# Moving the segment search's indirect reads into the next block of a one-core language-model tower

## The chip, the cores and the metric

One core of one Trainium2 chip runs the whole program. The metric is the device time of one execution in microseconds. Three runs of the kernel before are given, and one further execution was taken by the hardware profiler; all spans and starts below are of that one.

## The reference, cut to what matters

The reference is a tower of two layers over 8 sentences of 1024 tokens with 64 features: a token embedding, an attention over 255 named words, a graph step over 262144 edges with four heads whose results choose experts, then a causal attention and a second set of experts. Two things matter here.

The graph step sums over the edges that arrive at each node:

```python
e = jax.nn.leaky_relu(a_src[src] + a_dst[dst], negative_slope=0.2)
e_max = jax.ops.segment_max(e, dst, num_segments=M)
ee = jnp.exp(e - e_max[dst])
denom = jax.ops.segment_sum(ee, dst, num_segments=M)
```

The kernel sorts the edges by their destination, so it needs for each of 8192 nodes where its run of edges starts and ends in the sorted list. The other thing is the first layer's attention, whose values depend on the words alone (256 of them), so that the kernel computes them once for each word and weighs them by how often each word occurs in a sentence:

```python
a = jax.nn.softmax(a, axis=1)
bb = jnp.einsum('bsdh,bshw->bdhw', a, vg)
bsum = jnp.sum(bout, axis=2)
y = bsum * jax.nn.sigmoid(1.702 * bsum)
```

## The kernel before, in words

`build_tower` runs stages one after the other. Each stage is a block with one program for each engine; the engines meet at the block's end, so nothing of the next block starts before the slowest engine and its waits are through. Within a block engines pass data on by counting semaphores; `Done` is a counter of VectorE's own steps.

The stages around the change are, in order: `sort_edges` (sorts the edges, while TensorE and ScalarE fill the word distances), `lay_codes`, `find_segments`, `word_values`, then `clear_semaphores` (SP clears every semaphore used since the last clearing, 92 of them here) and `kind_table`.

`find_segments` (L862) writes the sorted destinations to DRAM as 4096 rows of 64 (`sorted_dst`, L903), fills `start_rows` with zeros (L910, four DMAs of 1 MB from a zeroed tile), and finds for each of 128 x 64 nodes which row of 64 its run begins in: TensorE counts the partitions and blocks that lie before the node (L923, L924), VectorE turns the counts into a block number (L970 to L980). GpSimd then reads that row for each node: 64 indirect DMAs, each of 128 rows of 256 bytes, into the tile `got`, which lies in the memory of `node_i` (L897). VectorE waits for all 64, compares them with the node's own number (L987, 4096 columns), adds up (L989), makes the start (L991), SP shifts one column by one partition (L914), and VectorE makes the end, the flag for nodes without edges, and two integer tiles (L997 to L1003). These two are read in `send_nodes` and `finish_graph`, much later.

`word_values` (L369) starts with GpSimd clearing half of `e` twice (L394) and ScalarE taking exponentials of the word distances (L400). VectorE counts how often each word occurs in each sentence, 4 x 8 instructions over 1024 columns with two SBUF inputs, the words and the mask `chosen` (L450), and multiplies the counts into the values (L457, 16 instructions, two SBUF inputs). TensorE makes 16 denominators (L413) and then 16 head sums, two halves of the words by eight heads, each of eight matmul passes of 512 columns into one of two PSUM tiles (L424). For each of the 16, VectorE takes the product with the inverse denominator (L471, its input from PSUM) and adds it to the total (L475). TensorE waits with sum n until the product of sum n - 2 is read. A gate, a transposition and an output projection follow (L478 to L493).

The graph's last stage, `finish_graph`, also issues 64 indirect reads from GpSimd (L1829), there beside VectorE's work, among it eight products of two SBUF inputs, `one_hot` (L1927).

The waits on which the order of the work around the change hangs are these:

```python
pool.wait_ge(blocks_ready, 1)          # find_segments, GpSimd, ahead of the 64 reads
pool.wait_ge(kept, 16)
dve.wait_ge(got_in, 16 * TILES)        # find_segments, VectorE, L986
sp.wait_ge(start_ready, 1)             # find_segments, SP, ahead of the shifted column
sp.wait_ge(filled, 1 + 16 * GH)        # find_segments, SP, at the end
if n >= 2:
    pe.wait_ge(num_read, n - 1)        # word_values, TensorE, ahead of head sum n
```

Of the kernel before, what the change touches and what calls it, by code (L numbers as in the profile page):

```python
# [5 lines left out]
F32 = mybir.dt.float32  # L6
BF16 = mybir.dt.bfloat16
I32 = mybir.dt.int32
# [3 lines left out]
AX = mybir.AxisListType  # L12

P = 128
BATCH, SEQ, D = 8, 1024, 64
NODES = BATCH * SEQ
TILES = NODES // P
# [12 lines left out]
class Stage(ExitStack):  # L30
# [9 lines left out]
    def sb(self, name, shape, dt=F32):  # L40
        return self.enter_context(self.nc.sbuf_tensor(self.tag + name, shape, dt))
# [327 lines left out]
def word_values(nc, c, w, tab_h, tab_x, t, words, chosen, chosen_table, plain_table):  # L369

    HALF, BLOCKS, PAIRS = t.HALF, t.BLOCKS, t.PAIRS
    with Stage(nc, c) as ctx:
# [16 lines left out]
        with nc.Block() as block:  # L389

            @block.gpsimd
            def _(pool):
                for h in range(2):
                    nc.gpsimd.memset(e[(1 - h) * HALF:(2 - h) * HALF, h], 0.0).then_inc(cleared, 1)  # L394

# [48 lines left out]
            def _(dve):  # L444
# [15 lines left out]
                done.add(v.memset(total[:, :], 0.0))  # L460
                done.add(v.memset(mixed_t[D:D + 1, :, :, :], 1.0))
# [6 lines left out]
                for dh in range(2):  # L468
                    for head in range(HEADS0):
# [5 lines left out]
                        done.add(v.tensor_tensor(total[:, dh], total[:, dh], part[:, n % 2], ALU.add))  # L475
                        n += 1
# [385 lines left out]
def find_segments(nc, c, sorted_keys, sorted_dst, start_rows, not_first, minus_low, has_none, start_i, end_i, empty):  # L862

    with Stage(nc, c) as ctx:
# [3 lines left out]
        previous, zero_fill = sb("previous", [P, 1]), sb("zero_fill", [P, COLS])  # L868
        node_i = sb("node_i", [P, TILES, P], I32)
        mine_i, mine = sb("mine_i", [P, TILES], I32), sb("mine", [P, TILES])  # L870
# [4 lines left out]
        less, found = sb("less", [P, TILES, BLOCKS]), sb("found", [P, TILES])  # L875
        block_i = sb("block_i", [P, TILES], I32)
        got = node_i[:, 0:TILES // 2, :].rearrange("p t n -> p (t n)").bitcast(F32).rearrange("p (t n) -> p t n", n=BLOCK)
        valid, total, after = sb("valid", [P, 1]), sb("total", [P, 1]), sb("after", [P, TILES])
        start, count = sb("start", [P, TILES]), sb("count", [P, TILES])
        lead_ps = [ctx.ps(f"lead_ps{j}", [P, 16, BLOCKS]) for j in range(TILES // 16)]  # L880
        which_ps, total_ps = ctx.ps("which_ps", [P, TILES]), ctx.ps("total_ps", [P, 1])
        names, filled, step, dst_ready, part_ready, shifted, kept, below_ready, matched, blocks_ready, start_ready, next_in = (
            ctx.sem(s) for s in ("names", "filled", "step", "dst_ready", "part_ready", "shifted", "kept", "below_ready", "matched",
                                 "blocks_ready", "start_ready", "next_in"))
        got_in = ctx.pool_sem("got_in")

        with nc.Block() as block:

            @block.gpsimd
            def _(pool):  # L890
# [3 lines left out]
                pool.wait_ge(blocks_ready, 1)  # L894
                pool.wait_ge(kept, 16)
                for t in range(TILES):
                    nc.gpsimd.indirect_dma_start(got[:, t], None, sorted_dst,  # L897
                                                 bass.IndirectOffsetOnAxis(ap=block_i[:, t:t + 1], axis=0)).then_inc(got_in, 16)

            @block.sync  # L900
            def _(sp):
                sp.wait_ge(dst_ready, 1)
                sp.dma_start(sorted_dst.rearrange("(p b) n -> p (b n)", p=P), dst[:, :]).then_inc(kept, 16)  # L903
# [8 lines left out]
                sp.wait_ge(start_ready, 1)  # L912
                with nc.allow_non_contiguous_dma(reason="one column"):
                    sp.dma_start(after[0:P - 1, TILES - 1:TILES], start[1:P, 0:1]).then_inc(next_in, 16)  # L914
# [14 lines left out]
            def _(dve):  # L929
# [46 lines left out]
                done.add(v.tensor_scalar(start[:, :], which_ps[:, :], -1.0, float(BLOCKS), ALU.add, ALU.mult))  # L976
# [1398 lines left out]
```

## Time and profile before

| what | value |
|---|---|
| runs (us) | 3343.44, 3347.77, 3348.16 |
| median (us) | 3347.77 |
| profiled execution (us) | 3346.45 |
| its span, first to last instruction (us) | 3344.5 |
| granted TensorE clock, mean of the span | 0.823 |

A line of the timeline gives the start in us from the span's start, the duration in us, the engine, the line of the kernel, the operation, the output and its inputs with their shapes, and in brackets how long the engine had been idle before it and what ended that. A line of a tile's view gives the minimum, median and maximum duration of one instruction in ns and the first and last start. PEclk is the granted TensorE clock, 1.00 for 2.4 GHz and 0.50 for 1.2 GHz. POOL is GpSimd, DVE is VectorE, ACT is ScalarE, PE is TensorE, SP is SyncE.

### The profile page before, as it was taken

Reading aid. Unit: us, or ns where it says so; the run is one execution under the profiler, and the core shown is the slowest. Engines: PE = TensorE matmul, PEld = TensorE weight load, DVE = VectorE, ACT = ScalarE, POOL = GpSimd, SP = SyncE. Lnnn points to the kernel's source line nnn. Section 1 sums busy time; section 2 is a strip of 40 time slices with the busy share of each in tenths; the row PEclk is TensorE's granted clock in tenths of the full one; section 3 lists DMA queues with packets and bytes.
Section 4 is the critical chain, followed back from the end, with each engine's and each line's share of the span. In section 5 each row is a group of like instructions: output and inputs, shape, how many; then the busy total and the mean of one; then the engine's idle time right before and its main releaser. Section 6 shows DMA issues by size and latency. Waiting matters only on the chain. (4 is left out here: it accounts for less than half of the span.)

```text
span 3344.5 us, 63916 instructions
## 1 busy us (share of the span) xinstructions
PE 2313.0 (69%) x25783; PEld 1820.2 (54%) x25783; DVE 2393.8 (72%) x4731; ACT 803.6 (24%) x1592; POOL 449.7 (13%) x546
## 2 busy tenths in 40 slices
PE   2888993777603865206888888888854295999568
PEld 1455683666503423206888888888854173433446
DVE  3788899888707474126999999999981555365468
ACT  0343693666501013000000000000001142133333
POOL 0000000000170000340001010010107050000036
PEclk9999996888755876558999999999975696599579
DMA  2999400000110000112222222222211100000000
GB/s 79 286 297 289 148 1 0 1 1 1 68 26 1 0 0 0 26 51 82 88 94 103 92 107 92 90 107 88 107 57 10 30 0 1 0 0 0 0 8 25
DMA packets 78192, 205.49 MB, mean 61 GB/s; under 512 B 22534, under 2 KB 40326, under 8 KB 74632
## 3 DMA queue, kind: packets, MB, share of 16 engines
q1 hardware_dynamic: 69640, 176.07, 16.6%
q10 hardware_dynamic: 2304, 25.17, 1.8%
q0 software_dynamic: 6144, 3.03, 0.6%
q8 instruction: 45, 0.74, 0.1%
q14 instruction: 59, 0.48, 0.0%
HBM read 168.14 MB, written 36.04 MB: 61 GB/s over the span
## 5 line engine op out<-in xcount | busy, mean ns | idle before, releaser
L1655 PE MATMUL s_row_ps<-s_table,s_hot 128*128 128x96 bf16 x18432 | 834.5, 210 | 132.7 <-DVE s_hot L1697 132.7
L1655 PEld LDWEIGHTS s_row_ps<-s_table,s_hot 128*128 128x128 bf16 x18432 | 826.3, 101 | 140.8 <-issue 138.9
L263 PE MATMUL s_dist_ps<-s_gap,s_pick 128*128 128x256 f32 x2048 | 492.4, 392 | 15.6 <-ACT s_gap L279 15.5
L279 ACT ACTIVATE s_gap<-s_query,s_negkey 128x256 f32<-128x256 f32 x1024 | 428.2, 503 | 115.2 <-PE s_dist_ps L263 110.5
L263 PEld LDWEIGHTS s_dist_ps<-s_gap,s_pick 128*128 128x128 f32 x2048 | 383.9, 193 | 121.3 <-ACT s_gap L279 45.7
L1709 DVE COPY_PREDICATED s_got<-s_masks,s_row_ps 128x128 f32<-128x128 uint8 x1536 | 316.2, 293 | 25.5 <-PE s_row_ps L1655 21.8
L1697 DVE TENSOR_SCALAR s_hot<-s_code,s_code_name 128x2048 bf16<-128x2048 f16 x384 | 328.7, 911 | 5.5 <-DMA s_code<-code_row 5.5
L1683 ACT ACTIVATE s_weight<-s_ex 128x1024 f32<-128x1024 f32 x16 | 16.9, 1058 | 946.8 <-DVEq L1743 946.8
L1290 PE MATMUL s_hid_ps<-s_x_t,s_w_sb 128*128 (+1 forms) x256 | 137.9, 627 | 118.1 <-DVE s_x_t L1340 118.1
L1672 POOL TENSOR_TENSOR s_product<-s_got,s_att 128x2048 f32<-128x2048 f32 x16 | 78.5, 4906 | 934.9 <-DVE s_got L1709 934.9
L1302 PEld LDWEIGHTS s_y_ps<-s_w_sb,s_hid 128*128 128x128 f32 x1024 | 132.7, 191 | 61.0 <-issue 54.7
L664 DVE SCALAR_TENSOR_TENSOR s_kept<-s_hi,s_half_p,s_row_ps 128x1024 f16<-128x1024 uint8 x128 | 163.0, 1274 | 1.1 <-PE s_row_ps L682 1.1
L1354 POOL TENSOR_TENSOR s_y<-s_y,s_gates 128x256 f32<-128x256 f32 (+1 forms) x128 | 105.3, 827 | 299.2 <-DVE s_y L1332 298.2
L1302 PE MATMUL s_y_ps<-s_w_sb,s_hid 128*128 128x64 f32 (+1 forms) x1024 | 132.2, 273 | 0.8 <-DVE s_y L1332 0.8
L657 DVE TENSOR_SCALAR s_hot<-s_lo,part_f 128x2048 f16<-128x2048 f16 x128 | 96.3, 753 | 48.2 <-DMA s_lo<-lo_row 45.4
L413 PE MATMUL s_den_ps<-s_count,s_e 128*128 128x8 f32 x128 | 27.4, 361 | 142.4 <-DVEq L454 142.4
L1332 DVE TENSOR_TENSOR s_y<-s_y_ps,s_b_sb 128x256 f32<-128x256 f32 (+1 forms) x128 | 70.6, 556 | 77.1 <-PE s_y_ps L1302 73.5
L682 PE MATMUL s_row_ps<-s_hot,s_table 128*64 128x512 f16 x512 | 81.8, 399 | 55.3 <-DVE s_hot L657 53.9
L891 POOL IOTA s_node_i<- 128x8192 int32 x1 | 7.2, 7163 | 827.3 <-POOLq L1570 827.3
L1325 ACT ACTIVATE s_hid<-s_hid_ps,s_b_sb 128x512 f32<-128x512 f32 x128 | 87.9, 687 | 123.2 <-PE s_hid_ps L1290 123.0
L747 DVE TENSOR_TENSOR s_sorted_keys<-s_cols 128x512 f32<-128x512 f32 x150 | 103.4, 689 | 18.2 <-ACT s_cols L852 18.0
L1438 POOL DMA_INDIRECT start_rows<-s_heads,s_start_i x64 | 62.9, 983 | 377.5 <-DVE s_heads L1428 358.4
(431 smaller groups left out, 3130.3 us busy)
## 6 DMA issues: line engine op xcount, KB each, us to landing
s_lo<-lo_row SPq DMA_DIRECT2D x128, 512.0 KB, 5.7
s_code<-code_row SPq DMA_DIRECT2D x128, 512.0 KB, 3.6
slot_rows<-s_rows ACTq DMA_DIRECT2D x16, 1536.0 KB, 5.4
s_hi<-hi_row SPq DMA_DIRECT2D x256, 64.0 KB, 4.3
s_words_i<-in_tokens SPq DMA_DIRECT2D x1, 4096.0 KB, 12.0
start_rows<-s_zero_fill SPq DMA_DIRECT2D x4, 1024.0 KB, 7.7
s_rows<-start_rows SPq DMA_DIRECT2D x1, 4096.0 KB, 12.7
x_rows<-s_x_t SPq DMA_DIRECT2D x1, 2048.0 KB, 11.8
```

What stands on the lines that cost most here:

```text
L263: nc.tensor.matmul(self.dist_ps[row % 2][:, :], self.pick[:, HALF - 1 - u:3 * HALF - 1 - u], self.gap[:, n % self.AHEAD], start=False, sto ...
L279: self.nc.scalar.activation(self.gap[:, n % self.AHEAD], self.query[:, row // 4], ACT.Relu, bias=self.negkey[:, n:n + 1]).then_inc(self.ga ...
L657: v.tensor_scalar(hot[:, g % 2], lo[:, g % 4], c.part_f[:, 0:1], None, ALU.is_equal).then_inc(hot_ready, 1)
L664: v.scalar_tensor_tensor(kept[:, g % 2], hi[:, g % 4], half_p[:, 0:1], row_ps[g % 2][:, :], ALU.is_equal, ALU.mult).then_inc(kept_ready, 1)
L747: done.add(v.tensor_tensor(new[0], low, high, low_op))
L1290: nc.tensor.matmul(hid_ps[e][:, :, :], w1_sb[:, e], x_t[:, bass.ds(first, T4)], start=True, stop=True).then_inc(hid_done, 1)
L1302: end = nc.tensor.matmul(y_ps[k % 2][:, :, :].rearrange("p e d -> p (e d)")[:, e * width:(e + 1) * width], hid[:, half, e, k], w2_sb[:, e] ...
L1325: nc.scalar.activation(hid[:, half, e], hid_ps[e][:, :, :], ACT.Gelu, bias=b1_sb[:, e:e + 1]).then_inc(hid_read, 1)
L1354: nc.gpsimd.tensor_tensor(y[:, k % 4], y[:, k % 4], gates[:, bass.ds(i * N + k, 1)].squeeze(1).unsqueeze(2).to_broadcast([P, E, D]), ALU.m ...
L1655: last = nc.tensor.matmul(row_ps[half][:, k, 0:SLOTS * GF], hot[:, half, m, k * P:(k + 1) * P], table[:, s, m].rearrange("p k f -> p (k f) ...
L1697: v.tensor_scalar(hot[:, g % 2, m], code[:, g % 4], code_name[:, m:m + 1], None, ALU.is_equal).then_inc(hot_ready, 1)
L1709: last = v.copy_predicated(got[:, b % 2, at + s * HC:at + (s + 1) * HC], masks[:, k, g * GC + s * HC:g * GC + (s + 1) * HC].unsqueeze(2).t ...
```

## The change

The tiles that the search's last part needs move into a new class `Bounds`, made in the enclosing stage, so that they live on through `word_values`. `find_segments` ends with the block numbers and the total. In `word_values` GpSimd issues the 64 reads behind its two clears, SP has the shifted column, and VectorE does the rest in steps, one behind the addition of each head sum from the fifth on. The comparison and the reduction are halved (2048 columns each). `got` has memory of its own, of which `find_segments` uses one half for `less` and the other for `zero_fill`; `part`, `gate` and `mixed_t` of `word_values` now lie in the memory of the gaps and the distances, and the clear of a row of `mixed_t` waits for the exponentials. The diff, cut:

```diff
 def word_values(..., bounds):
-        total, part = sb("total", [P, 2, BATCH, D]), sb("part", [P, 2, BATCH, D])
-        gate = sb("gate", [P, 2, BATCH, D])
-        mixed_t = sb("mixed_t", [D + 1, 2, BATCH, P])
+        total = sb("total", [P, 2, BATCH, D])
+        gate, part = (t.gap[:, 4 * j:4 * j + 4].rearrange("p (d a) (b e) -> p d (a b) e", d=2, e=D) for j in range(2))
+        mixed_t = t.dist[0:D + 1, 0:BATCH].rearrange("p (d a) (b n) -> p d (a b) n", d=2, n=P)
...
                     nc.gpsimd.memset(e[(1 - h) * HALF:(2 - h) * HALF, h], 0.0).then_inc(cleared, 1)
+                bounds.gather(pool)
+
+            @block.sync
+            def _(sp):
+                bounds.shift(sp)
...
                 done.add(v.memset(total[:, :], 0.0))
+                dve.wait_ge(e_ready, 2)
                 done.add(v.memset(mixed_t[D:D + 1, :, :, :], 1.0))
...
                         done.add(v.tensor_tensor(total[:, dh], total[:, dh], part[:, n % 2], ALU.add))
+                        if n >= 4:
+                            bounds.bound_step(dve, n - 4)
                         n += 1
...
+class Bounds:
...
+    def gather(self, pool):
+        for t in range(TILES):
+            self.nc.gpsimd.indirect_dma_start(self.got[:, t], None, self.sorted_dst,
+                                              bass.IndirectOffsetOnAxis(ap=self.block_i[:, t:t + 1], axis=0)).then_inc(self.got_in, 16)
+
+    def shift(self, sp):
+        sp.wait_ge(self.start_ready, 1)
+        with self.nc.allow_non_contiguous_dma(reason="one column"):
+            sp.dma_start(self.after[0:P - 1, TILES - 1:TILES], self.start[1:P, 0:1]).then_inc(self.next_in, 16)
+
+    def bound_step(self, dve, n):
+        v, got, half = self.nc.vector, self.got, slice(0, TILES // 2)
+        if n == 0:
+            dve.wait_ge(self.got_in, 16 * TILES)
+            v.tensor_copy(self.after[:, TILES - 1:TILES], self.total[:, :]).then_inc(self.ended, 1)
+        if n in (0, 1):
+            half = slice(n * TILES // 2, (n + 1) * TILES // 2)
+            v.tensor_tensor(got[:, half], got[:, half], self.mine[:, half].unsqueeze(2).to_broadcast([P, TILES // 2, BLOCK]),
+                            ALU.is_lt).then_inc(self.counted, 1)
+        elif n in (2, 3):
+            half = slice((n - 2) * TILES // 2, (n - 1) * TILES // 2)
+            dve.wait_ge(self.counted, n - 1)
+            v.tensor_reduce(self.count[:, half], got[:, half], AX.X, ALU.add).then_inc(self.counted, 1)
+        elif n == 4:
...
+            v.scalar_tensor_tensor(self.start[:, :], self.found[:, :], float(BLOCK), self.count[:, :], ALU.mult, ALU.add).then_inc(self.start_ready, 1)
+        elif n == 5:
...
+        elif n == 8:
+            dve.wait_ge(self.next_in, 16)
...
+        elif n == 10:
+            dve.wait_ge(self.ended, 5)
+            v.tensor_copy(self.end_i[:, :], self.after[:, :])
+            v.tensor_copy(self.start_i[:, :], self.start[:, :])
...
-def find_segments(nc, c, sorted_keys, sorted_dst, start_rows, not_first, minus_low, has_none, start_i, end_i, empty):
+def find_segments(nc, c, sorted_keys, bounds, start_rows, not_first, minus_low, has_none):
...
-                pool.wait_ge(blocks_ready, 1)
-                pool.wait_ge(kept, 16)
-                for t in range(TILES):
-                    nc.gpsimd.indirect_dma_start(got[:, t], None, sorted_dst,
-                                                 bass.IndirectOffsetOnAxis(ap=block_i[:, t:t + 1], axis=0)).then_inc(got_in, 16)
...
-                dve.wait_ge(got_in, 16 * TILES)
-                done.add(v.tensor_tensor(got[:, :, :], got[:, :, :], mine[:, :].unsqueeze(2).to_broadcast([P, TILES, BLOCK]), ALU.is_lt))
...
-                v.tensor_copy(start_i[:, :], start[:, :])
+                v.tensor_copy(bounds.total[:, :], total_ps[:, :])
```

## Rows read from the trace of the kernel before

**Rows 1.** The page's first part: busy us (share of the span) x instructions.

```profile
PE 2313.0 (69%) x25783; PEld 1820.2 (54%) x25783; DVE 2393.8 (72%) x4731; ACT 803.6 (24%) x1592; POOL 449.7 (13%) x546
```

**Rows 2.** Windows: from:to, us, PE, PEld, DVE, ACT, POOL busy, PEclk, DMA share, GB/s.

```profile
924.40:1005.90 81.50, 0.00 (x0) 0.00 (x0) 0.15 (x1) 0.00 (x0) 60.58 (x64) 0.50 0.12 26
...
1018.60:1061.40 42.80, 0.00 (x0) 0.01 (x1) 41.43 (x65) 8.51 (x3) 7.01 (x2) 0.50 0.00 0
1061.40:1088.70 27.30, 27.28 (x128) 27.30 (x129) 12.35 (x18) 0.00 (x0) 0.00 (x0) 0.50 0.00 1
1088.70:1147.90 59.20, 57.73 (x129) 25.17 (x129) 23.36 (x34) 0.00 (x0) 0.00 (x0) 0.96 0.00 0
```

**Rows 3.** Timeline of VectorE in the segment search.

```profile
913.38 2.29 DVE L961 TENSOR_TENSOR s_not_first<-s_dst 128x2047 bf16<-128x2047 f32 x1
...
921.19 2.29 DVE L973 TENSOR_REDUCE s_found<-s_less 128x64 f32<-128x2048 f32 x1
...
924.12 0.19 DVE L980 CAST s_block_i<-s_found 128x64 int32<-128x64 f32 x1
924.24 0.15 DVE L982 COPY s_total<-s_total_ps 128x1 f32<-128x1 f32 x1
...
1005.92 4.42 DVE L987 TENSOR_TENSOR s_node_i<-s_node_i,s_mine 128x4096 f32<-128x4096 f32 x1 [81.35 <-DMA s_node_i<-sorted_dst,s_block_i]
...
1017.48 0.23 DVE L997 TENSOR_TENSOR s_no_edges<-s_after,s_start 128x64 f32<-128x64 f32 x1 [2.08 <-DMA s_after<-s_start]
...
1018.21 0.20 DVE L1003 CAST s_start_i<-s_start 128x64 int32<-128x64 f32 x1
```

**Rows 4.** The view of the tile that the 64 reads fill.

```profile
L897 POOL DMA_INDIRECT s_node_i<-sorted_dst,s_block_i x64: 940/944/1141, 924.6 to 1003.4; - x64
...
  issue: 19.2, 63
...
DMA to landing us min/median/max: 2.3/2.4/2.6
```

**Rows 5.** Timeline at the start of the word values: clears, first and last count, weights.

```profile
1018.66 7.06 POOL L394 MEMSET s_e<- 64x4096 f32 x2 [14.27 <-SPq L389]
...
1018.72 1.28 DVE L450 SCALAR_TENSOR_TENSOR s_match<-s_words,s_block_word,s_chosen 128x1024 f32<-128x1024 bf16 x1 [0.32 <-PEq L887]
...
1059.92 1.28 DVE L450 SCALAR_TENSOR_TENSOR s_match<-s_words,s_block_word,s_chosen 128x1024 f32<-128x1024 bf16 x1
...
1061.36 9.72 DVE L457 TENSOR_TENSOR s_weighed<-s_count,s_value 128x512 f32<-128x512 f32 x16
```

**Rows 6.** Timeline at the fifth head sum: its product, its addition, the sixth's product.

```profile
1108.70 0.69 DVE L471 TENSOR_TENSOR s_part<-s_num_ps,s_inv 128x512 f32<-128x512 f32 x1 [2.02 <-PE s_num_ps L424]
...
1109.42 0.69 DVE L475 TENSOR_TENSOR s_total<-s_total,s_part 128x512 f32<-128x512 f32 x1
...
1112.13 0.69 DVE L471 TENSOR_TENSOR s_part<-s_num_ps,s_inv 128x512 f32<-128x512 f32 x1 [2.02 <-PE s_num_ps L424]
```

**Rows 7.** Timeline of the graph's last stage: indirect reads beside two-input products.

```profile
2514.94 2.36 DVE L1927 TENSOR_TENSOR s_one_hot<-s_carry,iota_b 128x1024 bf16<-128x1024 bf16 x2 [0.21 <-issue]
2515.02 1.96 POOL L1829 DMA_INDIRECT s_mine<-slot_rows,s_end_i  x1 [0.30 <-issue]
...
2518.53 0.95 POOL L1829 DMA_INDIRECT s_mine<-slot_rows,s_end_i  x1 [0.30 <-issue]
...
2518.65 1.23 DVE L1927 TENSOR_TENSOR s_one_hot<-s_carry,iota_b 128x1024 bf16<-128x1024 bf16 x1 [1.35 <-PEq L1851]
...
2524.35 1.22 DVE L1927 TENSOR_TENSOR s_one_hot<-s_carry,iota_b 128x1024 bf16<-128x1024 bf16 x1 [4.47 <-PEq L1851]
...
2524.78 1.61 POOL L1829 DMA_INDIRECT s_mine<-slot_rows,s_end_i  x1 [0.30 <-issue]
```

**Rows 8.** DMA traffic from 905 to 925, in 40 slices of 0.5 us.

```profile
GB/s 262 492 311 492 360 180 0 1 10 84 444 362 427 459 328 508 377 426 442 344 508 360 426 442 360 492 360 410 426 360 98 16 16 16 0 0 0 0 0 0
```

**Rows 9.** Timeline: VectorE's first instruction behind the clearing of 92 semaphores.

```profile
1176.33 0.23 DVE L1521 COPY s_feats<-s_plain_table 128x128 f32<-128x128 f32 x1 [6.32 <-PEq L58]
```

More of the change, by code:

```diff
@@ L366, in _, with word_values @@
                 nc.scalar.mul(t.negkey[:, :], key[:, :, :].rearrange("p a u -> p (a u)"), -1.0)
-def word_values(nc, c, w, tab_h, tab_x, t, words, chosen, chosen_table, plain_table):
+def word_values(nc, c, w, tab_h, tab_x, t, words, chosen, chosen_table, plain_table, bounds):
     HALF, BLOCKS, PAIRS = t.HALF, t.BLOCKS, t.PAIRS
@@ L874, in find_segments @@
         ones_b = sb("ones_b", [P, 1], BF16)
[L875 to L879, printed above, removed]
+        less = bounds.got[:, 0:TILES // 2].rearrange("p t (two b) -> p (t two) b", two=2)
+        found, block_i = bounds.found, bounds.block_i
+        valid, which = sb("valid", [P, 1]), sb("which", [P, TILES])
         lead_ps = [ctx.ps(f"lead_ps{j}", [P, 16, BLOCKS]) for j in range(TILES // 16)]
         which_ps, total_ps = ctx.ps("which_ps", [P, TILES]), ctx.ps("total_ps", [P, 1])
[L882 to L885, printed above, removed]
+        names, filled, step, dst_ready, part_ready, shifted, kept, below_ready, matched = (
+            ctx.sem(s) for s in ("names", "filled", "step", "dst_ready", "part_ready", "shifted", "kept", "below_ready", "matched"))
         with nc.Block() as block:
@@ L975, in _ @@
                 done.add(v.tensor_scalar(found[:, :], found[:, :], -1.0, 0.0, ALU.add, ALU.max))
[L976 removed]
+                done.add(v.tensor_scalar(which[:, :], which_ps[:, :], -1.0, float(BLOCKS), ALU.add, ALU.mult))
                 done.wait(dve)
[L978 removed]
+                done.add(v.tensor_tensor(found[:, :], found[:, :], which[:, :], ALU.add))
                 done.wait(dve)
[L980 removed]
+                v.tensor_copy(block_i[:, :], found[:, :])
                 dve.wait_ge(matched, 2)
[L982 to L1003 removed]
+                v.tensor_copy(bounds.total[:, :], total_ps[:, :])
 def load_words(nc, c, w, words, chosen):
@@ L2264, in build_tower @@
                 with Stage(nc, c) as u:
+                    bounds = Bounds(nc, u, sorted_dst, start_i, end_i, no_edges)
                     wt = WordTiles(nc, u)
@@ L2273, in build_tower @@
                         lay_codes(nc, c, sorted_keys, code_row, masks)
-                        find_segments(nc, c, sorted_keys, sorted_dst, start_rows, not_first, minus_low, has_none, start_i, end_i, no_edges)
-                    word_values(nc, c, w, tab_h, tab_x, wt, words, chosen, chosen_table, plain_table)
+                        find_segments(nc, c, sorted_keys, bounds, start_rows, not_first, minus_low, has_none)
+                    word_values(nc, c, w, tab_h, tab_x, wt, words, chosen, chosen_table, plain_table, bounds)
                 clear_semaphores(nc, c)
```

49 lines of the change are left out of this document (23 added, 26 removed).

## The prediction

> **What bounds the kernel now.** I read the page first: no engine is busy for the whole span, VectorE leads with 72% [rows 1], so the kernel is a row of stages and each stage has a bound of its own. Then the busy time by windows around the change [rows 2]. In the first window, 81.5 us long, GpSimd alone works (60.58 us) while TensorE, VectorE and ScalarE stand; in the three that follow it is VectorE (counting the words), then TensorE (denominators), then TensorE again (head sums), and GpSimd is empty but for 7.01 us. Then VectorE's timeline [rows 3]: the block numbers are cast at 924.12, the total is copied at 924.24, and the comparison that needs the 64 fetched blocks starts at 1005.92 after 81.35 us of idling on that DMA. The last step ends at 1018.21 + 0.20 = 1018.41. All of it lies on the path, because the block ends in a barrier of all engines. Last the gathers themselves: 64 of them, first at 924.6, last at 1003.4 [rows 4], so one each 78.8 / 63 = 1.25 us, 0.94 us of work and 0.30 us to the next; the last lands 1005.92 - 1003.4 = 2.5 us after its start. Their bound is GpSimd's pace of issue, not the transfers.
>
> **What comes off the path.** After the change the segment search ends with the copy of the total, at 924.24 + 0.15 = 924.39, instead of 1018.41: 94.02 us. The zero fill of the score rows, on SP's queue, can't hold the barrier up: its traffic ends at slice 31 of half-microsecond slices from 905, so at 920 [rows 8]. The gather no longer waits by itself for the sorted rows; the barrier behind SP's wait does that, and their store was issued before the fill.
>
> **What goes in beside other work.** From here times of the word values are those of before minus 94.02; the first count starts at 1018.72 - 94.02 = 924.70 [rows 5].
>
> GpSimd: its two clears come first, 7.06 us [rows 5], to 931.7; then 64 gathers. Alone they take 63 x 1.25 + 2.5 = 81.3 us, so all have landed at 1013.1. They don't run alone. Until 1059.92 + 1.28 - 94.02 = 967.2 VectorE counts, 32 instructions with two inputs in SBUF, one each (1059.92 - 1018.72) / 31 = 1.33 us; then 16 products for the weights, also of two SBUF inputs, 9.72 / 16 = 0.61 us each, to 977.1. What such an instruction does to a gather is seen in the graph's last stage [rows 7]: a gather takes 0.94 us, but one that began inside a 1.22 us product of two SBUF inputs (2524.35 to 2525.57) took 1.61 and ended 0.82 after it. At 2515.02 one took 1.96: 0.81 after the first of two such products back to back, during the second. So a gather's early step waits for VectorE's instruction to end, gets in between two of them, and then needs 0.82 + 0.30 + about 0.1 us until the next one asks. Beside the counts that is one gather for each count, 1.33 us: (967.2 - 931.9) / 1.33 = 26.5. Beside the weights it is one for each three, 1.81 us: 9.8 / 1.81 = 5.4. So 32 are issued by 977.1; 31 more intervals of 1.25 put the last at 1015.9, landing at 1018.4. The additions to the total (0.69 us, two SBUF inputs [rows 6]) meet some: I add 0.6. Landed: 1019.0. The ends are 1013.1 (no hindrance) and, if they don't get in at all before 977.1, 977.1 + 81.3 = 1058.4. I take 1019.0, for the rows show gathers getting in.
>
> The Trainium skill, page "SBUF — State Buffer", section "Who interferes with whom", says that a Vector instruction with two SBUF inputs contends with a GpSimd instruction that reads SBUF. By that rule the gather, which reads its block numbers there, waits as [rows 7] show; without it all would have landed at 1013.1 and the sum below would lose its last term.
>
> VectorE: the new wait stands in its queue behind the fifth head's addition, 1109.42 + 0.69 - 94.02 = 1016.1 [rows 6]. So it waits 1019.0 - 1016.1 = 2.9 us. Queued behind it are the products of heads six to sixteen, for which TensorE waits (two PSUM buffers), and ScalarE's exponential after them. The steps put between the sums: a copy (0.15), two comparisons and two reductions over half of the old 4096 columns. Of 2048 columns such an instruction took 2.29 and 2.29 us [rows 3]. VectorE idles 2.02 us before each product [rows 6], a period of 1112.13 - 1108.70 = 3.43. So the sixth product is 2.9 + 0.15 + 2.29 - 2.02 = 3.3 late, and three more steps add 0.27 each: 4.1. TensorE starts a sum when the product two before it is read, which leaves 3.43 - 0.69 = 2.7 of room. It loses 4.1 - 2.7 = 1.4, with one semaphore hop 1.5 us. Without the wait it would lose nothing (0.15 + 4 x 0.27 = 1.2 is under 2.7). The later steps are of 64 columns, 0.2 us each, inside the 2.02.
>
> SP: the shifted column is one small DMA issued behind the eighth step's sum and asked for four sums later, 13.7 us; VectorE waited 2.08 us for it before [rows 3]. It is hidden unless the sums stop. SP's other work in this block: none. Three semaphores go and four come: one more to clear, 6.32 us / 92 [rows 9] = 0.07 us.
>
> The memory that the part sums, gates and mixed rows now share with the gaps and distances costs one wait for the two exponentials, which end inside the counting window [rows 2], before VectorE asks. TensorE's clock: granted 0.50 (1.2 GHz) in the idle windows, the counting and all denominators, and 0.96 over the sums [rows 2]. The idle stretch ahead of the denominators gets 94 us shorter and stays at the same level, so I cost that at nothing.
>
> **Sum**, against the profiled execution: 3346.45 - 94.02 + 1.5 + 0.07 = 3254.0. That execution lies 1.3 under the median of the runs, 3347.77, so the median to expect is **3255**.
>
> **The rivals.**
> 1. The gathers are not hindered, or the sums' own slack takes the wait: 3346.45 - 94.0 + 0.1 + 1.3 = **3254**. For it: most of [rows 4] runs at 0.94. Chance 0.15.
> 2. The forecast, with a wait of 0 to 6 us at the fifth sum: chance 0.62.
> 3. Gathers and counts slow each other a little: 43 two-input instructions (27 counts, 16 weights) stretched by up to 0.2 us, 9 us on the path: 3256 to **3264**. Against it: the two products of [rows 7] took 2.36 together, with a gather let in between. Chance 0.09.
> 4. The gathers starve until 977.1, landing at 1058.4. VectorE waits 42.3 instead of 2.9, TensorE loses 40.8, and its clock falls back, which costs once more what it does at the sums' start (0.96 over 59.2 us [rows 2] is 4.7 us at half speed, 2.4 lost): 3254 + 39.3 + 2.4 + 1.3 = **3297**. For it: VectorE leaves only 0.05 us between two counts. Against it: the gather at 2515.02. Chance 0.07.
> 5. VectorE waits out each gather. The rows have one product beginning inside a gather (2518.65 in 2518.53 to 2519.48) and it took its 1.23, so this has little for it. If each of 43 instructions were held for the 0.82 that the gather has left, the path would gain 35 us: 3254 + 35 = **3289**. Chance 0.05. The same page's section "two separate sides" says that whoever of the two starts first keeps the shared pair for the whole instruction; by that rule this rival holds, and the trace's one case speaks against it.
> 6. The other side: VectorE's two-input instructions in the counting block are held until the gather let in before them has landed. A landing takes 2.3 to 2.6 us [rows 4]; over 43 instructions that is 99 to 112 us against 94 saved. It decides from 94 / 43 = 2.19 us each; at the median 2.4 it gives 3347.8 - 94 + 103 = **3357**. Against it: the same 1.23. Chance 0.02.
> That the change doesn't do what it says is rival 4 and in part 5.
>
> **How the numbers follow.** The likeliest case gives 3255. Cases 1 to 3, 0.86 of the chance, lie between 3254 and 3264; the runs of before spread over 4.7 us, and a rise of the clock a few microseconds earlier or later in a stage is in that spread, so I widen to 3248 to 3266. Cases 4 to 6 are left out. Some 0.2% is what a measurement of this kernel can tell, 6.7 us: cases 1 to 5 are faster, 0.98; case 6 straddles the upper bound (99 gives +5, 112 gives +18), 0.01 each.
>
> **What would show it.** The first count some 0.3 us after the total's copy; gathers with starts 1.33 us apart beside the counts, 1.8 beside the weights, 1.25 after; counts still 1.33 apart; an idle stretch of VectorE of about 3 us on the gather's DMA after the fifth addition, and sums 3.43 apart from the tenth on. The forecast is wrong if counts stretch (3, 5, 6), if the first gathers wait until 967 or 977 (4), or if anything behind the word values changes its length.

## The result, and the profile after

| what | before | after |
|---|---|---|
| runs taken together (us) | 3343.44, 3346.16, 3347.77, 3348.16 | 3244.30, 3247.03, 3247.84, 3249.41 |
| median (us) | 3346.97 | 3247.44 |
| ratio, 95% interval | | 0.9703 (0.9687 to 0.9720) |
| profiled execution, its span (us) | 3346.45, 3344.5 | 3244.30, 3242.0 |
| granted TensorE clock, mean | 0.823 | 0.833 |

The change is 3% faster. The forecast, 3255 with a range from 3248, lies 7.6 us above the measured median, and the range misses it by 0.6.

First the page's busy shares, which answer to [rows 1]. The work is the same, and VectorE has two instructions more:

```profile
PE 2306.2 (71%) x25783; PEld 1815.6 (56%) x25783; DVE 2392.2 (74%) x4733; ACT 803.2 (25%) x1592; POOL 452.3 (14%) x546
```

Then the windows of the word values, from the first count on, against [rows 2], with the same columns:

```profile
923.50:966.20 42.70, 0.00 (x0) 0.00 (x0) 41.39 (x64) 8.51 (x3) 34.52 (x29) 0.50 0.08 19
966.20:993.50 27.30, 27.24 (x128) 27.27 (x129) 12.66 (x18) 0.00 (x0) 20.67 (x22) 0.50 0.12 27
993.50:1052.70 59.20, 56.98 (x129) 24.92 (x129) 32.76 (x46) 0.67 (x1) 15.28 (x16) 0.97 0.05 10
```

The 81.5 us window in which GpSimd worked alone is gone. GpSimd's time now stands beside the counts (34.52), the denominators (20.67) and the head sums (15.28), and the first two windows are as long as before, 42.7 and 27.3 us. The steps that VectorE took over lie in the sums' window, in which it is busy for 32.76 instead of 23.36 us. VectorE's timeline shows the seam of the two blocks and the first steps:

```profile
923.11 0.15 DVE L1035 COPY s_total<-s_total_ps 128x1 f32<-128x1 f32 x1
923.56 1.28 DVE L455 SCALAR_TENSOR_TENSOR s_match<-s_words,s_block_word,s_chosen 128x1024 f32<-128x1024 bf16 x1 [0.30 <-PEq L948]
...
964.77 1.28 DVE L455 SCALAR_TENSOR_TENSOR s_match<-s_words,s_block_word,s_chosen 128x1024 f32<-128x1024 bf16 x1
...
966.21 9.98 DVE L462 TENSOR_TENSOR s_weighed<-s_count,s_value 128x512 f32<-128x512 f32 x16
...
1012.75 0.69 DVE L477 TENSOR_TENSOR s_gap<-s_num_ps,s_inv 128x512 f32<-128x512 f32 x1 [2.02 <-PE s_num_ps L429]
1013.48 0.69 DVE L481 TENSOR_TENSOR s_total<-s_total,s_gap 128x512 f32<-128x512 f32 x1
1014.86 0.15 DVE L896 COPY s_after<-s_total 128x1 f32<-128x1 f32 x1 [0.69 <-DMA s_got<-sorted_dst,s_block_i]
1014.93 2.28 DVE L899 TENSOR_TENSOR s_got<-s_got,s_mine 128x2048 f32<-128x2048 f32 x1
1017.13 0.69 DVE L477 TENSOR_TENSOR s_gap<-s_num_ps,s_inv 128x512 f32<-128x512 f32 x1
...
1029.92 0.69 DVE L477 TENSOR_TENSOR s_gap<-s_num_ps,s_inv 128x512 f32<-128x512 f32 x1 [0.67 <-PE s_num_ps L429]
...
1033.35 0.69 DVE L477 TENSOR_TENSOR s_gap<-s_num_ps,s_inv 128x512 f32<-128x512 f32 x1 [1.91 <-PE s_num_ps L429]
...
1041.55 0.22 DVE L915 TENSOR_TENSOR s_no_edges<-s_after,s_start 128x64 f32<-128x64 f32 x1
```

The first count follows 0.30 us behind the barrier. Counts remain (964.77 - 923.56) / 31 = 1.33 us apart and 1.28 long, as in [rows 5]; the 16 weights take 9.98 instead of 9.72 us. The wait for the reads is 0.69 us, not 2.9. The eleventh product begins at 1033.35, 20.60 us behind the fifth. In the kernel before, where the fifth began at 1108.70 [rows 6], it is 20.60 as well:

```profile
1129.30 0.69 DVE L471 TENSOR_TENSOR s_part<-s_num_ps,s_inv 128x512 f32<-128x512 f32 x1 [2.02 <-PE s_num_ps L424]
```

So after the wait and four long steps TensorE had lost nothing. The step that reads the shifted column (1041.55) has no wait in front of it. GpSimd's timeline:

```profile
930.77 1.74 POOL L884 DMA_INDIRECT s_got<-sorted_dst,s_block_i  x1 [0.18 <-issue]
...
937.93 1.03 POOL L884 DMA_INDIRECT s_got<-sorted_dst,s_block_i  x1 [0.30 <-issue]
939.26 1.03 POOL L884 DMA_INDIRECT s_got<-sorted_dst,s_block_i  x1 [0.30 <-issue]
...
967.17 1.14 POOL L884 DMA_INDIRECT s_got<-sorted_dst,s_block_i  x1 [0.30 <-issue]
968.62 0.95 POOL L884 DMA_INDIRECT s_got<-sorted_dst,s_block_i  x1 [0.30 <-issue]
969.87 0.94 POOL L884 DMA_INDIRECT s_got<-sorted_dst,s_block_i  x1 [0.30 <-issue]
```

Beside the counts a read takes 1.03 us and one is issued every 1.33, one for each count. Beside the weights (966.2 to 976.2) it takes 0.94 and one is issued every 1.25, its undisturbed pace in [rows 4]. The tile's view has all 64 in one line, the first at 930.8 and the last at 1012.5:

```profile
L884 POOL DMA_INDIRECT s_got<-sorted_dst,s_block_i x64: 940/947/1741, 930.8 to 1012.5; - x64
```

### The profile page after: what moved, and what is told of

It reads as the page before. It is cut to its first block and busy times, and to the rows that moved or that the text cites. A ratio compares the mean times of both kernels' runs of the same rounds, so it can differ in the third digit from the quotient of the medians.

```text
span 3242.0 us, 63918 instructions
## 1 busy us (share of the span) xinstructions
PE 2306.2 (71%) x25783; PEld 1815.6 (56%) x25783; DVE 2392.2 (74%) x4733; ACT 803.2 (25%) x1592; POOL 452.3 (14%) x546
## 5 line engine op out<-in xcount | busy, mean ns | idle before, releaser
L1257 PE MATMUL s_turn_ps<-ident,s_stage 128*64 128x128 f32 x192 | 42.6, 379 | 96.6 <-DVE s_stage L1232 95.3
L1322 PEld LDWEIGHTS s_hid_ps<-s_x_t,s_w_sb 128*128 128x128 f32 x256 | 41.0, 198 | 124.4 <-issue 124.4
## 6 DMA issues: line engine op xcount, KB each, us to landing
x_rows<-s_x_t SPq DMA_DIRECT2D x1, 2048.0 KB, 11.8
```

The lines of the kernel that those rows point to most:

```text
L1322: nc.tensor.matmul(hid_ps[e][:, :, :], w1_sb[:, e], x_t[:, bass.ds(first, T4)], start=True, stop=True).then_inc(hid_done, 1)
```

## The experiments

**Both kernels again: what repeats.** A single pair of traces can't tell a stage's gain from chance, so the unaltered kernels ran again, the changed one twice (a second and third time) and the one before twice.

> The changed kernel itself, once more, for a second trace and five more timed runs. From the first count of the words to the first copy behind the clearing of the semaphores the first trace had 154.6 us, the kernel before 157.6; the 3.0 us between them lie in the sums (0.8) and the output projections (2.3), where TensorE was granted 0.73 instead of 0.50. Theory A (the granted clock changes level at moments that are not tied to the program, so this part is chance): that stretch comes out elsewhere between 154 and 158, and the time lies at 3244 to 3250. Theory B (the shorter idle ahead brings the higher clock earlier for good): 154.6 within 0.3 and the projections again near 4.8 us.

> The kernel before, once more, for a second trace. Theory A: the stretch from the first count to the first copy behind the clearing is elsewhere between 154 and 159 us, and the projections take anything from 4.5 to 7.1 us. Theory B: 157.6 within 0.3, projections 7.1 us. The time: 3343 to 3349, no change.

> The kernel before, a third trace: the output projections of the word values took 6.7 and 4.0 us in two traces. If their clock is chance they take anything between again; the graph's edge loop takes 935.4 to 936.0 us if its 1 to 2 us over the changed kernel's are tied to the kernel, anything from 933 to 936 if they are chance.

> The changed kernel, unaltered, a third time. If the change gains in its own stretch alone and what else separates two executions is chance, the stretch from the search's start to the kind table is 186.0 us again, or up to 188.3 where the projections run at the half clock (6.7 us from the first to the last instead of 4.4), and the rest from the kind table to the end lies between 2162 and 2169 us, as in the executions before and after the change. If the change had also taken time from the rest, that rest would lie below 2164 us in this execution too, against 2164.9 to 2168.2 in the three of the kernel before. Median of the times 3245 to 3249 us.

Medians: changed 3247.05 (5 runs, ratio 0.9704, 0.9691 to 0.9716) and 3246.93 (5 runs, 0.9706, 0.9693 to 0.9719); before 3346.75 (12 runs against 17 of itself, ratio 1.0005, 0.9995 to 1.0014) and 3346.35 (one run). Stretches of the three profiled executions of each, in us, by the starts of their first instructions:

| stretch | before | after | difference of means |
|---|---|---|---|
| up to the search | 893.3, 896.8, 896.7 | 892.2, 896.9, 892.8 | 1.6 |
| search to first count | 125.4, 125.3, 125.3 | 31.4, 31.4, 31.4 | 93.9 |
| first count to first denominator | 42.7, 42.7, 42.7 | 42.6, 42.7, 42.6 | 0.1 |
| first denominator to first head sum | 27.2, 27.3, 27.2 | 27.3, 27.2, 27.3 | 0.0 |
| head sums | 58.6, 58.1, 58.6 | 57.7, 57.7, 59.1 | 0.3 |
| output projections, first to last | 6.7, 4.0, 6.7 | 4.4, 4.5, 6.7 | 0.6 |
| VectorE's wait for the rows in `send_nodes` | 101.65, 101.77, 101.71 | 101.03, 101.22, 100.92 | 0.65 |
| causal attention, first to last score product | 183.0, 183.1, 182.9 | 182.0, 182.3, 181.9 | 0.9 |
| whole span | 3344.5, 3341.8, 3344.5 | 3242.0, 3249.9, 3241.9 | 99.0 |

Three rows repeat within a kernel and differ between the kernels: the search, by 93.9 us, and further behind the causal attention, by 0.9, and VectorE's wait in `send_nodes`, by 0.65, of which more below. Projections and sums come out differently in one and the same kernel, with the clock: the projections take 4.0 to 4.5 us or 6.7 in either. So theory A of the two expectations holds for them, and theory B falls with the kernel before at 4.0 and the changed one at 6.7.

The third trace of the changed kernel left both bounds that were given for it: 189.5 us from the search to the kind table (sums 59.1, projections 6.7), and 2159.6 behind it. By the sign that its expectation named, a rest below 2164, the change would have taken time from the rest too; but the second trace had 2167.0 there, among the 2164.9 to 2168.2 of the kernel before. Stages in which nothing was changed move by several us, so three traces of each can't place a gain of a few us there.

The timed runs can tell that it exists. The mean of all 63 of the kernel before is 3346.8 us and that of all 14 of the changed one 3247.6: 99.2 apart, with a standard error of 0.8 by the spread of the runs. The search, the attention and `send_nodes` give 95.5 of it.

**e4: the counts read one of their two inputs from PSUM.** ScalarE copies the mask into the head sums' two PSUM tiles, which stand empty then.

```diff
...
+                for j in range(2):
+                    nc.scalar.copy(chosen_ps[:, j * 512:(j + 1) * 512], chosen[:, j * 512:(j + 1) * 512]).then_inc(copied, 1)
...
+                dve.wait_ge(copied, 2)
...
-                            match[:, :], words[:, s * SEQ:(s + 1) * SEQ], t.block_word[:, b:b + 1], chosen[:, :],
+                            match[:, :], words[:, s * SEQ:(s + 1) * SEQ], t.block_word[:, b:b + 1], chosen_ps,
```

> The mask of the counts lies in PSUM (ScalarE copies it there first, some 1.2 us), so each count has one input in SBUF. Theory lock (a gather waits for a VectorE instruction with two SBUF inputs): gathers beside the counts take 0.94 us and start 1.25 us apart instead of 1.02 and 1.33, the first no longer takes 1.74, and the last lands some 2.5 us earlier counted from the clears. Rival (a gather waits for any VectorE instruction, or VectorE's pace sets its own): 1.33 apart as in the changed kernel. The time either way within 3 us of the changed kernel, later by the copy.

GpSimd's timeline beside the counts:

```profile
934.71 0.94 POOL L890 DMA_INDIRECT s_got<-sorted_dst,s_block_i  x1 [0.30 <-issue]
935.96 0.94 POOL L890 DMA_INDIRECT s_got<-sorted_dst,s_block_i  x1 [0.30 <-issue]
937.21 0.95 POOL L890 DMA_INDIRECT s_got<-sorted_dst,s_block_i  x1 [0.30 <-issue]
```

The reads run at 0.94 us and 1.25 apart beside counts of the same length, so it was the second SBUF input that drew them out to 1.03. The first step then finds them there, without a wait:

```profile
1017.37 0.14 DVE L902 COPY s_after<-s_total 128x1 f32<-128x1 f32 x1
```

It is no better as a kernel: 3252.82 us (ratio 0.9723, 0.9711 to 0.9736). The copy of the mask makes the first count 1.1 us late, and there was nothing left to win at the step. That is 5.8 us over the changed kernel, not the 3 at most that were expected; where the rest of it comes from stays open.

**e7: the steps begin behind the first head sum.** What does a wait cost that TensorE's room can't take?

```diff
-                        if n >= 4:
-                            bounds.bound_step(dve, n - 4)
+                        bounds.bound_step(dve, n)
```

> The steps begin behind the first head sum instead of the fifth, so VectorE waits for the gathers some 14 us (they land at 1014.9 in the changed kernel's trace, the first addition ends at 1000.9). By the prediction's formula TensorE loses the wait less the room of its two buffers, 14.0 - 1.5 = 12.5 us: 3260 against 3247.4. Rival 1 (the room is larger, VectorE's lateness is taken back by idle of 2 us a sum): under 6 us. Rival 2 (the clock falls back in the pause): 12.5 and some 2 to 5 us more.

VectorE's timeline at the first step:

```profile
1017.66 0.15 DVE L895 COPY s_after<-s_total 128x1 f32<-128x1 f32 x1 [12.63 <-DMA s_got<-sorted_dst,s_block_i]
```

TensorE's, at its first product behind the pause:

```profile
1020.67 9.53 PE L429 MATMUL s_num_ps<-s_weighed,s_e 128*128 128x512 f32 x15 [10.67 <-DVE s_gap L477]
```

And the windows around the wait (the last three columns are the granted clock, the DMA share and GB/s):

```profile
1003.00:1016.00 13.00, 7.00 (x17) 2.82 (x15) 1.38 (x2) 0.00 (x0) 9.95 (x11) 0.87 0.13 30
1016.00:1023.00 7.00, 2.33 (x3) 1.17 (x4) 5.30 (x5) 0.00 (x0) 0.16 (x1) 0.50 0.03 5
1023.00:1030.00 7.00, 7.00 (x13) 2.87 (x12) 6.76 (x7) 0.00 (x0) 0.00 (x0) 0.76 0.00 0
```

The wait is 12.63 us; less the room it should cost some 11.2. The sums took 72.8 us, 15.1 more than in the first two traces of the changed kernel and 13.7 more than in the third. TensorE stood for 10.67 us, and the clock, which had just risen, was 0.50 in the second window and, by the mean of the last, 0.76, came back only around 1026. That is rival 2 of the expectation: the formula's price, and 2 to 4 us more with the fall of the clock. The time was 3264.60 (0.9754, 0.9741 to 0.9766), 17 us over the changed kernel.

**e5: all steps behind the last head sum.**

```diff
                         done.add(v.tensor_tensor(total[:, dh], total[:, dh], part[:, n % 2], ALU.add))
-                        if n >= 4:
-                            bounds.bound_step(dve, n - 4)
                         n += 1
+                for m in range(11):
+                    bounds.bound_step(dve, m)
```

> The reads stay in the word values' block; VectorE's eleven steps run behind all head sums, ahead of the gate, instead of between the sums. Theory (between the sums they fill idle VectorE time and cost TensorE nothing): the steps come onto the path, 0.15 + 4 x 2.28 less overlaps, 0.2 to 0.45 for each of the five small ones and about 2.3 for the shifted column: 11 to 13 us over the changed kernel, 3258 to 3260. Rival (they delay TensorE when between the sums): less than 9 us over it.

VectorE's timeline behind the sums:

```profile
1058.55 4.48 DVE L899 TENSOR_TENSOR s_got<-s_got,s_mine 128x2048 f32<-128x2048 f32 x2
1062.95 4.47 DVE L904 TENSOR_REDUCE s_count<-s_got 128x32 f32<-128x2048 f32 x2
...
1070.06 0.23 DVE L915 TENSOR_TENSOR s_no_edges<-s_after,s_start 128x64 f32<-128x64 f32 x1 [2.14 <-DMA s_after<-s_start]
```

The steps stand from 1058.49 to 1070.98 with nothing beside them, and from the sums' end to the projections it takes 26.8 us instead of 15.0. So the place between the sums is worth 11.8 us. The time, 3264.32 (0.9748, 0.9733 to 0.9763), is 17 above the changed kernel, more than the 11 to 13 expected; 5 us of that are not in this stretch, and no run shows where they come from.

**e6: the reads back at the end of the search, the steps left between the sums.**

```diff
-                bounds.gather(pool)
...
+                pool.wait_ge(blocks_ready, 1)
+                pool.wait_ge(kept, 16)
+                pool.wait_ge(filled, 1 + 16 * GH)
+                bounds.gather(pool)
+                pool.wait_ge(bounds.got_in, 16 * TILES)
...
```

> The 64 reads are issued and awaited in the segment search again, with all memory and the steps as in the changed kernel; GpSimd waits for their landing there. Theory: 81.5 to 83 us (64 x 1.25 and the landing) come back to the path and nothing else, 3328 to 3331. The stages behind the word values tell whether the microseconds gained there are tied to the memory and program of the changed kernel (then the graph's edge loop takes 933.4 to 934.6 us as in three traces of it, and not the 935.4 to 936.0 of the kernel before) or not.

GpSimd's timeline at the seam:

```profile
1002.07 0.94 POOL L883 DMA_INDIRECT s_got<-sorted_dst,s_block_i  x1 [0.30 <-issue]
1010.13 3.51 POOL L394 MEMSET s_e<- 64x4096 f32 x1 [7.12 <-POOLq L947]
```

From the search to the first count it took 118.5 us, 87.1 more than in the changed kernel and some 5 more than was expected: 8.1 us lie between the start of the last read and the next block, where in the kernel before VectorE had the data 2.5 us after it [rows 3, 4]. The sums took 58.6 us, as in the kernel before: the steps between them cost nothing. The time was 3335.17 (0.9967, 0.9955 to 0.9980), above the 3328 to 3331 expected. Against the kernel before, 3347.15 us in the runs taken beside it, that is still 12.0 us less (11.0 by the means), and the shorter search explains 6.9 of them (125.4 - 118.5). So 4 to 5 us were gained without moving the reads; the attention (182.3 us) and the wait in `send_nodes` (101.12) give 1.3 of them.

The graph's edge loop, about which this expectation and that of the third trace asked, took 936.0, 935.4 and 933.7 us in the kernel before, 933.4, 934.4 and 933.2 in the changed one and 934.7 here: it varies within a kernel as much as between them.

**e8 and e11: TensorE kept busy ahead of the denominators.** The denominators run at the lower clock, 0.50 [rows 2]. In e8 TensorE makes 80 products of no use while VectorE counts, in e11 44.

```diff
+                for k in range(80):
+                    nc.tensor.matmul(num_ps[1][:, :, :], c.ident[:, :], t.query[:, 0:2], start=True, stop=True)
```

> TensorE runs 80 matrix products of 512 columns, whose results nobody reads, while VectorE counts the words. Theory (the granted clock follows what TensorE did just before): the clock is at 1.00 before the denominators begin; if it holds over their 27 us, these take some 14 to 18 us and the first sums lose their slow start of 3 us: 10 to 16 us faster than the changed kernel. Rival 1 (the denominators, with 8 columns each, let the clock fall back at once): 0 to 5 us faster. Rival 2 (the granted clock changes level at moments that are not tied to TensorE's work): no change.

> The changed kernel with 44 products of no use in TensorE's queue while VectorE counts (88 passes by the trace's record of 0.44 us, 39 us, beside 42.7 us of counting), so that the denominators start when they did. Main theory: the clock before the denominators is 1.0 instead of 0.5, and they take 22.9 us instead of 27.3, as behind the 80 products; the sums that follow 57.5 us instead of 57.7. The stretch from the search's start to the kind table 181 to 182 us instead of 186.0, the time 3241 to 3244 us. Rival 1, that the products themselves delay the denominators or the weights bound them: 186 us or more and a time of 3247 us or above. Rival 2, that the gain is given back because the clock of the sums falls after more work before them: den 22.9 us, sums over 60 us, stretch 186 us.

Windows of e8, from the last of those products on:

```profile
992.00:996.00 4.00, 4.00 (x34) 3.65 (x33) 0.00 (x0) 0.00 (x0) 3.08 (x4) 1.00 0.12 28
996.00:1000.00 4.00, 4.00 (x28) 4.00 (x27) 0.00 (x0) 0.00 (x0) 3.08 (x4) 0.70 0.13 30
1000.00:1015.00 15.00, 15.00 (x72) 15.00 (x71) 0.00 (x0) 0.00 (x0) 8.71 (x10) 0.50 0.11 23
```

Windows of e11: the last products, the pause, the first denominators:

```profile
950.00:966.20 16.20, 16.20 (x39) 7.15 (x38) 15.77 (x25) 0.00 (x0) 12.37 (x13) 1.00 0.11 24
966.50:969.20 2.70, 0.61 (x3) 0.04 (x1) 2.52 (x5) 0.00 (x0) 2.09 (x3) 1.00 0.11 27
969.20:973.00 3.80, 3.80 (x19) 3.80 (x19) 3.80 (x7) 0.00 (x0) 2.89 (x4) 0.51 0.11 24
```

In e8 the products took 71 us and held the denominators back by 27.7; the clock was 1.00 at the first denominators and 0.50 from 1000 on, though TensorE never stood, so they took 22.9 us instead of 27.3. In e11 they ended 2.1 us ahead of the denominators; the clock showed 1.00 in that pause and 0.51 over the first of these: 27.1 us, and from the search to the kind table 185.9 us, against 186.0 in two executions of the changed kernel. The main expectation of e11 failed. Times: 3270.23 (0.9776, 0.9762 to 0.9789) and 3247.80 (0.9708, 0.9695 to 0.9721), the second no better than the changed kernel.

**e12 and e13: why the causal attention got 0.9 us shorter.** It lies some 1.8 ms behind the change and has no edit in it. Compared instruction by instruction, VectorE stands once in each pass over a sentence, ahead of the last reciprocal. VectorE's timeline there, kernel before:

```profile
2999.07 0.15 DVE L2185 TENSOR_SCALAR s_peak<-s_peak 128x1 f32<-128x1 f32 x1
2999.28 0.16 DVE L2190 RECIPROCAL s_total<-s_total 128x1 f32<-128x1 f32 x1
```

The same two instructions of the changed kernel:

```profile
2898.23 0.15 DVE L2217 TENSOR_SCALAR s_peak<-s_peak 128x1 f32<-128x1 f32 x1
2898.33 0.16 DVE L2222 RECIPROCAL s_total<-s_total 128x1 f32<-128x1 f32 x1
```

From one start to the next it is 0.21 us before and 0.10 after. So it is, to 0.01, in six of the eight sentences; at one more, the first, it is 0.47 against 0.10. Either the two halved steps, which make VectorE's program two instructions longer [rows 1], shift the place of everything behind them, or the tiles lie elsewhere. e12 is the kernel before with two idle copies in the search; e13 is the changed kernel with both steps whole, two instructions fewer.

```diff
                 done.add(v.tensor_copy(after[:, TILES - 1:TILES], total[:, :]))
+                done.add(v.tensor_copy(count[:, 0:1], total[:, :]))
+                done.add(v.tensor_copy(count[:, 1:2], total[:, :]))
```

```diff
-        if n in (0, 1):
-            half = slice(n * TILES // 2, (n + 1) * TILES // 2)
-            v.tensor_tensor(got[:, half], got[:, half], ...
+            v.tensor_tensor(got[:, :], got[:, :], ...
-        elif n in (2, 3):
...
+        elif n == 2:
+            dve.wait_ge(self.counted, 1)
+            v.tensor_reduce(self.count[:, :], got[:, :], AX.X, ALU.add).then_inc(self.counted, 1)
...
```

> The kernel before with two more small copies on VectorE in the segment search, where it waits 81 us for the reads, so that VectorE's program ahead of the causal attention is as long as the changed kernel's (two instructions more), while all tiles lie where they did. In the causal attention a pass over one sentence took 22.89 us in three executions of the kernel before (VectorE stands 0.11 to 0.13 us longer ahead of the last reciprocal of each pass, 0.22 instead of 0.10 from the instruction before it), and 22.78 in nine of kernels with the change. Theory A, that the place of the instructions in VectorE's program makes the stop: 0.10 here too, a pass of 22.78, and 182.0 to 182.5 us from the first to the last score product instead of 182.9 to 183.1. Theory B, that it comes from the memory in which the tiles lie: 0.22, 22.89, 182.9 to 183.1. In the word values nothing changes: 125.3 us from the search's start to the first count.

> The changed kernel with the comparison whole (4096 columns, 4.42 to 4.48 us) behind the fifth addition and the reduction whole behind the seventh, instead of two halves each. VectorE's program is two instructions shorter by it, as long as that of the kernel before. In the sums: the sixth product begins at 4.45 us after the copy instead of 2.27, so about 3.1 us after it was due, and the reduction makes the eighth as late, against 2.7 us of room, so TensorE loses 0.4 to 1 us at each, and the sums take 58.2 to 59.7 us instead of 57.7 (at the same clock). Rival: the room is larger than the rows said, the halves were worth nothing, 57.7. In the causal attention theory A (place in VectorE's program) expects the stop of the kernel before again, 0.22 us ahead of the last reciprocal of each pass, and 182.9 to 183.1 us from the first to the last score product; theory B (memory) expects 182.0 to 182.5. The time 3248 to 3250 us.

The same two instructions in e12:

```profile
2997.50 0.15 DVE L2187 TENSOR_SCALAR s_peak<-s_peak 128x1 f32<-128x1 f32 x1
2997.60 0.16 DVE L2192 RECIPROCAL s_total<-s_total 128x1 f32<-128x1 f32 x1
```

And in e13:

```profile
2903.54 0.15 DVE L2214 TENSOR_SCALAR s_peak<-s_peak 128x1 f32<-128x1 f32 x1
2903.75 0.16 DVE L2219 RECIPROCAL s_total<-s_total 128x1 f32<-128x1 f32 x1
```

The kernel before loses the stop by two copies (182.0 us for the scores), the changed kernel gets it back by two instructions fewer (183.0). So it is the place of the instructions in VectorE's program, and not the memory of the tiles. VectorE's wait in `send_nodes`, in the kernel before and in the changed one:

```profile
1485.82 13.06 DVE L1466 TENSOR_TENSOR_SCAN s_dst_term<-s_not_first,s_rows 128x2048 f32<-128x2048 bf16 x3 [101.65 <-DMA s_rows<-start_rows]
1388.42 17.37 DVE L1498 TENSOR_TENSOR_SCAN s_dst_term<-s_not_first,s_rows 128x2048 f32<-128x2048 bf16 x4 [101.03 <-DMA s_rows<-start_rows]
```

It goes the same way, 101.10 us in e12 and 101.68 in e13. In e4 that wait is 101.69 while the reciprocals stand 0.10 apart, so the two do not always move together.

The whole steps cost the sums nothing: with no wait before the comparison the sixth product was 2.3 us late and the eighth 2.4, both within the 2.7 of room. The 0.4 to 1 us expected at each didn't come, because the expectation had counted in the 0.69 us wait, and here the first sums ran longer at the half clock, so that the reads were there in time. The sums' 58.9 us are that clock, not the steps: from the fifth product to the last addition it is 38.5 us in both kernels. The time was 3251.57 (0.9717, 0.9701 to 0.9734), 4.5 us over the changed kernel's 3247.05. In its profiled execution the stop makes 1.0 us, the wait in `send_nodes` 0.65, the sums' clock 1.2 and the projections' 2.3 (6.7 instead of 4.4). The last two come and go in one and the same kernel, so they don't explain a difference of medians, and nearly 3 us of it stay open.

## Why the prediction missed

**What came off the path** held. 94.02 us were forecast; from the search to the first count it was 93.9 to 94.0 in every pair of executions. With the reads back in the search (e6) 87.1 of them came back.

**The reads beside the counts** held: one for each count, 1.33 us apart, counts not stretched. By the Trainium skill, page "SBUF — State Buffer", section "Who interferes with whom", a Vector instruction with two SBUF inputs contends with GpSimd's SBUF reads; e4 agrees, 1.03 us against 0.94.

**The reads beside the weights** are the step that failed: "Beside the weights it is one for each three, 1.81 us". Measured was 1.25, no delay at all beyond the first (1.14). The 1.81 was built from one read of [rows 7] that had met a 1.22 us product. Beside the weights, which last half as long, it is VectorE that gives way. The weights before and after, as minimum, median and maximum in ns:

```profile
L457 DVE TENSOR_TENSOR s_weighed<-s_count,s_value x16: 679/682/691, 1061.4 to 1070.4; 128x512 f32<-128x512 f32 x16
L462 DVE TENSOR_TENSOR s_weighed<-s_count,s_value x16: 677/682/726, 966.2 to 975.5; 128x512 f32<-128x512 f32 x16
```

From 968.62 on a read and every second weight start together, and those weights last 0.72 us instead of 0.68; the reads keep 0.94 and their pace of 1.25, and all 16 weights lose 0.26 us. No run shows why the short products yield and the long ones do not. So 34 reads were issued by the forecast's 977.1 (1.14 earlier in this trace's own time), not 32, and the 0.6 us added for the additions was too much as well. All had landed 91.3 us after the first count instead of 94.3, the wait was 0.69 us, the sixth product about 1 us late instead of 3.3, and **TensorE lost nothing instead of 1.5 us**. That was rival 1 for the sum: its condition, that the sums' own slack takes the wait, holds, and it had 0.15. e7 shows that the formula, wait less room, still gives most of the price of a longer wait.

**The rest of the program** is the other term that failed, and the larger one: the sum put everything outside the two blocks at nothing, without a row for it. Its own sign of being wrong, "if anything behind the word values changes its length", came true: the attention is 0.9 us shorter and the wait in `send_nodes` 0.65, both from two instructions more (e12, e13), and some 3.5 us more, below, have no known place.

**The clock** "cost at nothing" held for the idle stretch (denominators 27.3 at 0.50 in both), but the range gave the clock too little: the sums and projections of one kernel differ by up to 1.4 and 2.7 us from one execution to another.

**The base.** The median of three runs that the sum was set on, 3347.77, stands 1.2 us above the median of all 63 runs of the kernel before, 3346.5; the medians of the later sets lie between 3345.74 and 3348.32.

The sum: 92.45 us of gain were forecast for the profiled executions, and 99.0 is what the three of each kernel show on average. Of the 6.6 between them 1.5 is TensorE's loss that didn't come, 0.9 the attention and 0.65 `send_nodes`. The remaining 3.5 lie in rows that vary as much within one kernel (1.6 ahead of the search, 0.9 in sums and projections, 1.0 behind the kind table outside these two), so no trace places them. But they are not the chance of three executions, since the timed runs are 99.2 apart with a standard error of 0.8. e6, which kept 4 to 5 us with the reads back in the search, points to the changed program or the memory of its tiles rather than to the reads. The cause stays open.

**Rivals.** 3, 5 and 6 fall with the counts' 1.33 us and the weights' 0.26: no instruction of VectorE's was held for the rest of a read. The Trainium skill's page "SBUF — State Buffer" has, in its section "two separate sides", whoever starts first keep the shared pair for its whole instruction; this trace disagrees for VectorE beside a read in progress (32 counts of 1.28 us, and weights that lost 0.04 us at a read of 0.94). Rival 4, that the reads starve, falls with the 32nd, issued before 976. e7 has, for a wait of 12.63 us, both costs that rival 4 named for a long one, TensorE's loss and the fall of the clock.

## What to carry to other kernels

Indirect reads whose bound is GpSimd's issue cost almost nothing here beside another engine's stage (0.26 us on the weights). So look for a stage in which GpSimd is empty, and put the steps that use the data into gaps of a following one, late enough that the wait for the last landing stays under the room of its double buffer. When you price a collision, take the row whose instruction has the length of yours: a 1.22 us product and a 0.6 us one delay a read differently. A forecast to a few us needs the spread of each stage over several executions of the kernel before, not the spread of three end-to-end times alone. And a program that is edited in one place can change its time by some us in others, so the range needs room for that.

## What was not expected of the hardware

- Two VectorE instructions more, in the word values or (e12) in the search, took away a stop of 0.11 us in most passes of a loop 1.8 ms later (0.37 in the first) and 0.6 us of a wait in `send_nodes`; with two fewer both came back. No run shows what in the place makes it.
- The granted clock fell from 1.00 to 0.50 within 8 us of denominators of 8 columns while TensorE's busy time was full (e8), and within a pause of 2.1 us or just behind it (e11). In the kernel before these products had only been seen at 0.50.
- When GpSimd itself waits for its reads at a block's end, the next block begins 8.1 us after the last read's start (e6), against 2.5 us until VectorE has the data of such a read. The trace doesn't say what happens in the 5.6 us between.
